# A wait between the quarters of each low part that GpSimd makes

### What does this kernel compute?

```python
for i in range(4):
    h = _ln(x, ln1_g[i], ln1_b[i])
    q, k, v = jnp.split(h @ w_qkv[i], 3, axis=-1)
    x = _mha(_heads(q), _heads(k), _heads(v)) @ w_sa_o[i] + b_sa_o[i] + x
    h = _ln(x, ln2_g[i], ln2_b[i])
    q = h @ w_q[i]
    k, v = jnp.split(context @ w_kv[i], 2, axis=-1)
    x = _mha(_heads(q), _heads(k), _heads(v)) @ w_ca_o[i] + b_ca_o[i] + x
    h = _ln(x, ln3_g[i], ln3_b[i])
    x = jax.nn.gelu(h @ w_ff1[i] + b_ff1[i], approximate=False) @ w_ff2[i] + b_ff2[i] + x
...
```

### What does the change do?

Each of the first three quarters of a block's low part increments a new semaphore, `piece_done`, and GpSimd waits for it ahead of the next instruction. The arithmetic, the order of the lists and the increments of `w_split` stay.

```diff
-    dve_step = sem("dve_step")
+    dve_step, piece_done = sem("dve_step"), sem("piece_done")
...
+            pieces = 0
             for job in POOL_ORDER:
                 kind = job[0]
                 if kind == "wl":
...
                         last = nc.gpsimd.tensor_tensor(WL[:, slot_of(n), cc], stages[stage_of(n)][:, cc],
                                                        WH[:, slot_of(n), cc].bitcast(F32), ALU.subtract)
+                        if c0 + PIECE < BLK:
+                            pieces += 1
+                            last.then_inc(piece_done, 1)
+                            pool.wait_ge(piece_done, pieces)
                     last.then_inc(w_split[stage_of(n)], 1)
```

### Where does the old version spend its time?

One profiled execution on the slowest core, in us unless ns is written; L12 is line 12 of the kernel. 1 busy time (PEld: TensorE's weight loads), 2 busy tenths in 40 slices (PEclk: granted clock), 3 DMA queues, 4 the chain that ended last, 5 costly groups with the idle time before them and its releaser, 6 DMA issues.

```text
span 556.6 us, 12528 instructions; the slowest of 8 cores (549.0 to 556.6 us)
## 1 busy us (share of the span) xinstructions
PE 509.9 (92%) x4260; PEld 439.4 (79%) x4260; DVE 406.3 (73%) x791; ACT 336.3 (60%) x880; POOL 143.9 (26%) x201
## 2 busy tenths in 40 slices
PE   0499999999999989999999999997999999999874
PEld 0397978788988877889887987786987878889763
DVE  2578768786858769885667788877558678894865
ACT  2439668885458548775449477682358467774311
POOL 3003030124032513224214315225332230235200
PEclk9999999999999989999999999999999999999878
DMA  6622553232332233411622223312232121240200
GB/s 179 224 77 77 156 166 116 77 105 78 125 131 78 77 113 86 134 39 39 208 78 77 105 78 116 112 39 68 81 138 78 39 77 39 77 134 2 67 0 17
DMA packets 14989, 51.59 MB, mean 93 GB/s; under 512 B 1792, under 2 KB 2016, under 8 KB 14928
## 3 DMA queue, kind: packets, MB, share of 16 engines
q1 hardware_dynamic: 14928, 50.80, 28.6%
HBM read 50.57 MB, written 0.23 MB: 91 GB/s over the span
## 4 chain that ended last, share of the span: by engine, by line
PE 71%; DVE 10%; issue 6%; ACT 6%; DMA 5%; POOL 1%; SPq 0%; DVEq 0%; POOLq 0%; ACTq 0%
PE ps L555 9%; PE ps L722 8%; PE ps L541 8%; PE ps L542 7%; PE ps L543 7%; PE ps L746 6%; PE ps L582 5%; PE ps L588 5%; PE ps L583 5%; DMA stage<-weights 3%; ACT probs L850 3%; DMA values<-ctx_t 2%; PE ps L570 2%; PE ps L569 2%; PE ps L668 2%
## 5 line engine op out<-in xcount | busy, mean ns | idle before, releaser
L518 POOL TENSOR_TENSOR w_low<-stage,w_high 128x256 fp32r<-128x256 f32 x136 | 102.3, 783 | 251.7 <-ACT w_high L841 251.7
L850 ACT ACTIVATE probs<-ps,minus_max 112x112 f32<-112x112 f32 (+1 forms) x258 | 116.5, 500 | 35.9 <-DVE minus_max L1076 29.4
L841 ACT ACTIVATE w_high<-stage 128x1024 fp32r<-128x1024 f32 x78 | 82.6, 1072 | 25.9 <-DMA stage<-weights 12.0
L1076 DVE TENSOR_REDUCE minus_max<-ps 112x2 f32<-112x750 f32 x64 | 58.3, 933 | 13.4 <-PE ps L722 12.5
L555 PEld LDWEIGHTS ps<-ident,probs 112*125 112x125 f32 (+1 forms) x518 | 59.7, 175 | 10.5 <-issue 8.9
L582 PE MATMUL ps<-hT_high,w_high 128*128 128x224 f32 x256 | 65.3, 280 | 2.2 <-ACT values L841 1.4
L555 PE MATMUL ps<-ident,probs 112*125 112x112 f32 (+1 forms) x518 | 64.7, 271 | 2.0 <-DVE probs L1087 0.8
L583 PE MATMUL ps<-hT_high,w_low 128*128 128x224 f32 x256 | 64.6, 277 | 0.0
L850 ACT ACTIVATION_READ_ACCUMULATOR probs<-ps,minus_max 112x1 f32 x258 | 61.6, 242 | 0.0
L1014 DVE TENSOR_TENSOR w_low<-stage,w_high 128x1024 fp32r<-128x1024 f32 x44 | 54.0, 1234 | 9.2 <-ACT w_high L841 9.2
L508 POOL TENSOR_TENSOR rstd<-var_eps,minus_half 112x1 f32<-112x1 f32 x30 | 18.6, 620 | 143.7 <-DVE var_eps L986 143.6
(11 more groups left out here) (137 smaller groups left out, 1094.4 us busy)
## 6 DMA issues: line engine op xcount, KB each, us to landing
stage<-weights SPq DMA_DIRECT2D x78, 512.0 KB, 3.5
event_rows<-rows SPq DMA_DIRECT2D x14, 384.0 KB, 4.7
probs<-weights SPq DMA_DIRECT2D x4, 512.0 KB, 11.0
values<-ctx_t SPq DMA_DIRECT2D x2, 376.0 KB, 10.9
values<-weights SPq DMA_DIRECT2D x1, 512.0 KB, 11.8
kT<-weights SPq DMA_DIRECT2D x1, 512.0 KB, 12.3
X<-x SPq DMA_DIRECT2D x1, 224.0 KB, 3.3
out<-values SPq DMA_DIRECT2D x2, 112.0 KB, 1.9
```

Source lines behind the costliest of these rows:

```text
L518: last = nc.gpsimd.tensor_tensor(WL[:, slot_of(n), cc], stages[stage_of(n)][:, cc], WH[:, slot_of(n), cc].bitcast(F32), ALU.subtract)
L841: return nc.scalar.activation(o, i, ACT.Copy)
L850: last = nc.scalar.activation(p, s, ACT.Exp, bias=least, scale=scale, accum_out=total)
```

### What were the times without the change?

| | |
|---|---|
| time, median of 3 runs | 557.13 us (555.49 to 558.97) |
| profiled execution | 558.21 us, span of its slowest core 556.6 us |
| spans of the 8 cores | 549.0 to 556.6 us |
| granted TensorE clock, the 8 cores | 0.981 to 0.991 of full |
| busy, share of the span | PE 92%, PE weight load 79%, DVE 73%, ACT 60%, POOL 26% |
| the chain that ended last | PE 71%, DVE 10%, issue 6%, ACT 6%, DMA 5%, POOL 1% |

### What was expected?

It took the matmul engine, 92% busy with 71% of the chain, as the bound. A loss of 0.5 to 1.5 us less at most about 1 us given back made about +0.5: 557.5 us, range 552.5 to 562.

### Faster or slower?

The kernel now needs 1.1% less time.

The changed kernel took 551.52 us (549.21 to 553.56, 4 runs) against 557.13 us before; the ratio is 0.9892, 95% interval [0.9866, 0.9918]. It is faster by 1.1%.

What follows compares the result with a forecast made beforehand.

Steps and rivals of the forecast that it cites:

- what the change gives back: VectorE beside GpSimd's quarters: gaps may let it in sooner, 0.3 to 0.9 us per meeting, at most about 1 us.
- two scalings of the probabilities: VectorE's pair: 0.74 us with GpSimd idle, 1.68 us beside back-to-back quarters; taken as a sign that both engines contend.
- The norms it named only as losers: Norms whose root stands behind a block in GpSimd's list: some may lose a few tenths of a us more.
- 0.6 us a block: GpSimd's blocks: three own-engine waits of 0.2 us each lengthen a block from 2.8 to 3.4 us.
- the 21 us: GpSimd's time for 105 waits of 0.2 us; nearly all from idle time, against 255.9 us waiting for high parts.
- the loss at the end: Kernel's end: delay carried on by matmuls needing the block, DMAs needing its staging buffer, and some norms, 0.5 to 1.5 us.

Runs made afterwards that it cites:

- the kernel with twelve waits: Against the kernel before, the three waits between quarters stand only in the four blocks beside a held norm instruction: 550.46 us, ratio 0.9856 [0.9811, 0.9902].

### Why was the prediction wrong?

**What the change removed.** The gain comes from four layer-norm instructions of VectorE. In the kernel before each was held for 2.4 to 3.5 us by a run of GpSimd's quarters issued straight behind a reciprocal root; it needs 0.48 us. The matmul engine stood idle meanwhile. At two of the places it waited for the held instruction itself, at the other two for a VectorE instruction that came behind it in VectorE's list. Its idle time at the four places was 0.7, 1.8, 2.2 and 2.0 us before and 0.3 us in all after. From each held instruction on, the changed kernel is 0.8, 2.0, 2.9 and 2.9 us shorter (medians of eight cores), 8.5 us in all, of which 2.5 us are lost elsewhere. Waits between the quarters of those four blocks alone gave 550.46 us, ratio 0.9856 [0.9811, 0.9902]; waits in the other 31 blocks alone gave 556.69 us, ratio 0.9986 [0.9954, 1.0018], with three of the four holds in place; and four blocks that start behind the norm, with no gap at all, gave 550.74 us, ratio 0.9867 [0.9819, 0.9914]. The removal of these holds is the main cause, and it was shown from three sides.

**Two parts of it are indirect.** The third place came free because the second did. In each of the four kernels without the second hold (all 105 waits, waits in the four blocks, the blocks behind the norm, one wait behind the root) the third norm comes about 2 us sooner, its block's high part is not ready, and the block begins 0.3 us or more behind the norm's start; in the two kernels with the second hold (before the change, and with waits in the other 31 blocks) the block begins 0.13 us ahead of the norm and holds it. And some of the time is TensorE's clock. On four of eight cores of the kernel before, the granted clock was 0.5 of full (1.2 GHz) for 3.4 us, from about the end of the second of two idle times, 1.8 and 2.1 us, that the holds at the second and third place had caused. There the stretch from the third held norm to the next centring took 18.0 us, on the other four cores 16.9. No core of the four kernels without these holds shows the lower clock there.

**The step that failed.** The prediction put what the change gives back at about 1 us of the end at most. It sized that from two scalings of the probabilities, which took 1.68 us beside GpSimd and 0.74 us without, guessed a few us of VectorE's time in all, and counted 10% of that, VectorE's share of the chain. The sizing named the wrong instructions: the pair of scalings still took 1.67 us, since each of them already got in after one quarter, and all 128 of them rose from 49.6 to 51.0 us. The norms it named only as losers. The last factor was the large miss: VectorE's busy time fell by 6.4 us, and the kernel's time by 5.6 us, not by a tenth of that. A share of the chain is an average; the held norm, or what stands behind it in VectorE's list, is what the matmul engine waits for next. The sum came to +0.5 us; the measured difference is 557.13 - 551.52 = 5.6 us the other way, and the range, from 552.5 us, missed it by 1 us.

**What the profile of before could have told.** Two rows had it. The norm instructions had a mean of 776 and 607 ns but a median of 485 and 477 ns and a maximum of 2939 and 3465 ns, so a few were held for long. The chain of before shows one of them as 2.95 us, its longest single compute instruction. The matmul engine's waits point there only when they are listed one by one. Those that a norm ended came to 23.8 us in eight times, the largest that it had on another engine, but 19.2 us of them are two waits in the first 25 us, which have nothing to do with a hold; the same row still shows 20.9 us after the change. Twenty-six norm instructions of one shape should take one time; where they do not, look at each of the long ones.

**The cost side held in part.** The prediction took 0.6 us a block; the block went from 2.79 to 3.34 us. It expected GpSimd's idle time to take nearly all of the 21 us: GpSimd's wait for high parts fell from 255.9 to 244.2 us, and the new own waits show as 0.9 us. It put the loss at the end at 0.5 to 1.5 us. With the waits in the 31 other blocks alone the cores stood 0.5 to 1.0 us behind where the last centring begins, and with the waits in the four blocks alone the medians end 1.3 us earlier than with all 105: both lie in that span, from one profiled execution of each kernel. The 2.5 us that the changed kernel lost outside the four places is above it. Of that, 1.6 us went in the one stretch behind the first place, and the kernel with waits in the four blocks alone lost 1.4 us there too; so it is not the price of the other 31 blocks' waits. The times of those two kernels, 550.46 and 551.52 us, do not settle the rest.

**What holds the norm.** One gap after a quarter is enough: with the change the norm of layer 2, entry 0, took 0.87 us, the rest of the first quarter and its own time. A wait between the root and the first quarter is enough too, with the quarters back to back: 1.05 us for that norm, 0.50 us for the norm of layer 0, and 549.23 us in all, ratio 0.983 [0.9785, 0.9875]. That kernel also kept the stretch behind the first place at 15.7 us, as before the change, and lost nothing elsewhere; its time is not told apart from 550.46 and 550.74 us. The Trainium skill, page "SBUF — State Buffer", section "SBUF: two separate sides", says that a VectorE instruction with two inputs in SBUF and a GpSimd instruction that reads SBUF contend for one shared port pair, which the one that starts first has for its whole instruction while the other is fully blocked. This case's traces agree for a single quarter: a norm that met one ended 0.28 us behind that quarter's end. In the four places of before the block lasted over four or five instructions, and there the measurement decides: a queued run, not the one instruction, was the unit.

**What stays open.** Why a root straight ahead makes the run inseparable. Seven of GpSimd's blocks stand straight behind a root in its list. Four were issued at once, and all four held a norm instruction on all eight cores. The other three began behind a wait of 3 to 14 us for their high part; beside the first of these a centring was held to the end of one quarter at most, 1.05 us. In the same traces a norm was let in after one instruction where the bias addition stood between the root and the quarters (0.77 us), and after one or two where the quarters had begun behind a wait for a high part. Whether it is the root's operation, its one-column shape or how full the queue is was not tried.

### What carries over to other kernels?

Compare the mean, the median and the maximum of instructions of one shape. Here a maximum of six or seven times the median, on an instruction that the bottleneck engine waits for directly or through the list of its engine, was where the time lay. Where GpSimd releases a VectorE instruction and then has bulk work of its own on SBUF, try a wait before the bulk work. Waiting for GpSimd's own instruction (549.23 us) and for VectorE's (550.74 us) both did here; a wait of 0.14 us at each of four places bought 7.9 us together. Put such waits only at the places that meet; in 31 other blocks they bought nothing.

### What did the runs show of the hardware that was not expected?

- A norm instruction of VectorE (112 x 256, two inputs and the output in SBUF, 0.48 us alone) was held over three to four boundaries of back-to-back GpSimd instructions, 2.4 to 3.5 us, on all eight cores, and ended 0.28 us behind the last. That a hold runs to this point was the same for one quarter and for the whole run.
- Whether an instruction is held can differ between cores whose records show no difference. In the kernel with twelve waits the last centring began 0.10 us after the root in each core, with the first quarter 0.41 us behind its start (equal to within 0.002 us); six cores took 1.42 us and two 0.48 us.
- A wait of GpSimd for its own instruction before leaves a gap of 0.14 us; without it the next instruction starts 0.04 us before the end of the one ahead.
